# The layout in DRAM of attention scores that are read back onto all lanes

**Trace summary.** How to read it: one execution, slowest core, us unless ns; L and a number is a source line. 1 busy time by engine, 2 the same in 40 slices (tenths; PEclk the granted TensorE clock), 3 DMA queues, 4 the chain that set the end, 5 groups by cost and what they waited for, 6 DMA issues and landing times.

```text
span 1222.5 us, 41651 instructions
## 1 busy us (share of the span) xinstructions
PE 895.4 (73%) x19640; PEld 867.6 (71%) x19640; DVE 834.0 (68%) x1197; ACT 575.1 (47%) x314; POOL 158.7 (13%) x323
## 2 busy tenths in 40 slices
PE   4677775157387474874838747774899999999998
PEld 3677674156387473874738747774699999999998
DVE  5899987458388684887838888887544354344755
ACT  4777773457388383784837848874500000000000
POOL 1344440300000800008000070000000000000000
PEclk8888886578688686887867878877899999999999
DMA  8999972330401204014040030100000000000000
GB/s 291 396 414 412 418 320 47 83 49 3 70 3 25 49 3 64 10 19 55 4 61 12 19 55 3 42 3 2 1 2 2 2 2 2 1 2 2 10 14 14
DMA packets 53275, 91.20 MB, mean 75 GB/s; under 512 B 11248, under 2 KB 44272, under 8 KB 44784
## 3 DMA queue, kind: packets, MB, share of 16 engines
q1 hardware_dynamic: 52208, 88.35, 24.0%
q10 hardware_dynamic: 896, 0.20, 0.1%
HBM read 86.31 MB, written 2.23 MB: 72 GB/s over the span
## 4 chain that ended last, share of the span: by engine, by line
PE 44%; DVE 19%; ACT 15%; issue 13%; DMA 8%; ACTq 0%; POOL 0%; SPq 0%; DVEq 0%; POOLq 0%
PE bank L685 28%; ACT big L509 10%; PE bank L661 10%; DMA big<-in_adj_dram 7%; DVE big L918 6%; DVE big L774 6%; PE bank L668 4%; ACT mask L509 4%; DVE big L911 3%; DVE mask L911 2%; DVE rg L886 1%; DMA scratch_rows<-big 1%; PE bank L581 1%; PE bank L639 1%; PE bank L718 0%
## 5 line engine op out<-in xcount | busy, mean ns | idle before, releaser
L685 PEld LDWEIGHTS bank<-big,adj 128*128 128x128 fp8e4 x4096 | 337.9, 98 | 0.4 <-issue 0.2
L685 PE MATMUL bank<-big,adj 128*128 128x192 bf16 x4096 | 338.1, 246 | 0.0
L661 PE MATMUL bank<-aux,big 128*128 128x54 bf16 x5632 | 198.9, 194 | 179.6 <-issue 90.8
L509 ACT ACTIVATE big<-big,line 128x4096 fp8e4<-128x4096 f32 x68 | 256.1, 3794 | 156.8 <-PE bank L661 141.9
L661 PEld LDWEIGHTS bank<-aux,big 128*128 128x128 fp8e4 x5632 | 180.0, 102 | 187.8 <-issue 123.8
L911 DVE SCALAR_TENSOR_TENSOR big<-big,shifts,adj 128x1024 int32<-128x1024 int32 x136 | 182.7, 1360 | 60.1 <-ACT big L509 59.6
L668 PE MATMUL bank<-aux,adj 128*128 128x54 bf16 x4096 | 173.3, 198 | 14.2 <-issue 14.2
L509 ACT ACTIVATE mask<-big,line 128x4096 fp8e4<-128x4096 f32 x40 | 151.8, 3794 | 51.1 <-PE bank L661 50.9
L458 ACT ACTIVATE root<-stat,epsc 128x8 f32<-128x8 f32 (+2 forms) x21 | 6.3, 300 | 335.0 <-DVE stat L1040 257.1
L668 PEld LDWEIGHTS bank<-aux,adj 128*128 128x128 fp8e4 x4096 | 148.0, 103 | 14.6 <-issue 14.5
L615 PE MATMUL bank<-aux,big 128*128 128x64 bf16 x3072 | 117.3, 208 | 52.4 <-POOL aux L388 52.1
(11 more groups left out here) (155 smaller groups left out, 517.4 us busy)
## 6 DMA issues: line engine op xcount, KB each, us to landing
big<-in_adj_dram SPq DMA_DIRECT2D x64, 1024.0 KB, 7.5
big<-scratch_rows SPq DMA_DIRECT2D x7, 2048.0 KB, 28.1
big<-scratch_rows SPq DMA_DIRECT2D x4, 512.0 KB, 10.4
feat<-in_x_dram SPq DMA_DIRECT2D x2, 512.0 KB, 5.7
scratch_x<-big SPq DMA_DIRECT2D x4, 256.0 KB, 7.2
big<-scratch_x SPq DMA_DIRECT2D x1, 1024.0 KB, 4.9
out_dram<-feat SPq DMA_DIRECT2D x7, 128.0 KB, 2.0
scratch_rows<-big SPq DMA_DIRECT2D x4, 32.0 KB, 4.6
```

Of the source, the lines that this page charges most:

```text
L509: nc.scalar.activation(mask[k % RING].bitcast(FP8), s_row[e], ACT.Prelu, bias=line[:, 1, 2 * pr + e, k % T // 2:k % T // 2 + 1], scale=lin ...
L661: last = nc.tensor.matmul(bank[SUM_BANKS[e][it // PER_BANK]][:, c0:c0 + C3], m8[:, it * P:(it + 1) * P], g[:, jt, e, :, :].rearrange("p q ...
L685: last = nc.tensor.matmul(bank[SP_BANKS[it % ring]][:, 0:3 * F], adj8[:, jt, it * P:(it + 1) * P].bitcast(FP8), parts_of[:, w, jt, :, :].r ...
```

**Starting point.**

- median of 3 runs: 1225.28 us
- the profiled execution: 1224.29 us, of it span 1222.5 us
- busy: TensorE 895.4, VectorE 834.0, ScalarE 575.1, GpSimd 158.7 us
- adjacency load with layer 0: up to about 187 us
- scores, rows and start of the attention: 187 to 241 us
- the eight heads: 241 to 837 us
- layers 2 and 3: 837 us to the end
- chain that ended last: TensorE 44%, VectorE 19%, ScalarE 15%, issue 13%, DMA 8%
- DMA packets: 53275, 91.20 MB; 44272 of them under 2 KB

**Computes.**

```
feats   = (X @ W).reshape(-1, H, D)
a_self  = einsum('nhd,hd->nh', feats, att_self)
a_neigh = einsum('nhd,hd->nh', feats, att_neigh)
scores  = leaky_relu(a_self.T[:, :, None] + a_neigh.T[:, None, :], 0.2)
scores  = scores - 1e10 * (1 - A)
out     = relu(einsum('hij,jhd->ihd', softmax(scores), feats) + bias)
```

**Change tried.** The scratch `sc_rows` keeps its size, but its 512-byte rows (128 scores of one tile and head) change their order: before, row 8 t + h for tile t of 32; now, within a group of 8 tiles, all tiles of head 0, then all of head 1, and so on. The store writes the same 64 pieces of 512 bytes to other places. A head's row of 16 KB, which lay in 32 pieces of 512 bytes at a distance of 4 KB, lies now in 4 pieces of 4 KB at a distance of 32 KB, and every load is written in those pieces: a 2 MB load has 512 pieces instead of 4096. The order of SyncE's queue, all waits and all work on the other engines stay as they are.

```diff
-            s_of_head = sc_rows.rearrange("(t h) c -> h t c", h=H)
-            row_of_tiles = [row.rearrange("p (t c) -> p t c", c=P) for row in s_row]
+            s_of_tile = sc_rows.rearrange("(b h t) c -> b t h c", b=GROUPS, h=H)
+            s_of_head = sc_rows.rearrange("(b h t) c -> h b (t c)", b=GROUPS, h=H)
+            row_of_groups = [row.rearrange("p (b n) -> p b n", b=GROUPS) for row in s_row]
 
             def store_s(b):
                 sp.wait_ge(srow_copied, b + 1)
-                sp.dma_start(sc_rows[8 * H * b:8 * H * (b + 1), :], s_rows[:, b, :]).then_inc(srow_stored, 16)
+                sp.dma_start(s_of_tile[b], s_rows[:, b, :]).then_inc(srow_stored, 16)
 
             def load_s(b):
-                sp.dma_start(row_of_tiles[0][:, 8 * b:8 * b + 8, :], s_of_head[0:1, 8 * b:8 * b + 8, :].to_broadcast([P, 8, P]))\
+                sp.dma_start(row_of_groups[0][:, b:b + 1, :], s_of_head[0:1, b:b + 1, :].to_broadcast([P, 1, 8 * P]))\
                     .then_inc(row_loaded[0], 16)
...
-            sp.dma_start(row_of_tiles[1], s_of_head[1:2, :, :].to_broadcast([P, T, P])).then_inc(row_loaded[1], 16)
+            sp.dma_start(row_of_groups[1], s_of_head[1:2, :, :].to_broadcast([P, GROUPS, 8 * P])).then_inc(row_loaded[1], 16)
             for pr in range(1, PAIRS):
                 for e in range(2):
                     sp.wait_ge(row_free[e], 2 * pr)
-                    sp.dma_start(row_of_tiles[e], s_of_head[bass.ds(2 * pr + e, 1), :, :].to_broadcast([P, T, P])).then_inc(row_loaded[e], 16)
+                    sp.dma_start(row_of_groups[e], s_of_head[bass.ds(2 * pr + e, 1), :, :].to_broadcast([P, GROUPS, 8 * P])).then_inc(row_loaded[e], 16)
```

**Outcome.** Change in run time: -5.9%.

The changed kernel took 1153.03 us, median of four runs from 1151.39 to 1153.43, beside 1224.44 us of the kernel before in the same measurement: a ratio of 0.9413, 95% interval 0.9397 to 0.9429, 71 us faster. 1125 was forecast, with 1107 to 1163 as the range.

A forecast was written before the change was run, and what follows sets the result against it. The prediction took TensorE to be starved of instructions in seven stalls while 2 MB row loads run. Loads 86, head 0's row 14 and stores nothing made 100 us, from 1224.3 us profiled to 1125 us measured; range 1107 to 1163.

The forecast's parts named there:

- What bounds the kernel: In the heads, TensorE starves because its instructions do not get through while a row load runs; about 101 us.
- the seven stalls: TensorE's seven long "issue" waits inside runs of matmuls in the heads, about 101 us, expected to vanish.
- The inference from seven coincidences: Seven 2 MB loads beside seven TensorE stalls, with packet counts, taken to mean the loads keep instructions away; inferred, not shown.
- The 2 MB loads, time: Row loads for the heads behind head 0: landing in some 7 us instead of 28.1, near the adjacency's 412 GB/s.
- The 2 MB loads, reason: Supply of pieces or place read from holds row loads to 174 pieces a us; left open, short load chosen.
- I take 86: Gain in us from the seven vanished stalls in the heads, between VectorE's 84 and TensorE's 101.
- cover that goes: VectorE and ScalarE run ahead by the ring of six masks during a stall; that lead is lost.
- Head 0's row: Start of the heads: four parts landing in 3 to 4 us instead of 10.4, first matmul earlier, 14 us gained.
- The stores: Stores of 64 pieces of 512 bytes to scattered places, mostly beside the layer norm: no gain or cost taken.
- the loads are as slow as before: Rival: bytes from one place are the limit, 2 MB loads still take 28 us; 1225 us, chance 0.09.
- slower: Rival: byte rate stays and instructions get through less between longer pieces, each stall growing 9 us; 1277 us, chance 0.06.
- Half as good: Rival: 16 engines still meet at one place, a 2 MB load takes 14 us; 1159 us, chance 0.12.

The follow-up runs named there:

- the other distance: Kernel before's order with one empty row behind each tile's eight, so a head's 512-byte pieces stand 4608 bytes apart: 1153.44 us, 0.9422 of the kernel before.
- own pieces for each lane: Changed kernel with the seven 2 MB loads reading the adjacency matrix, 512-byte pieces 4 KB apart, different for each lane: 1160.31 us, one run.
- one piece: Changed kernel with scratch ordered by head, a row being 16 KB without a gap: 1147.14 us, 0.9357 of the kernel before.
- the kernel with the start alone: Changed kernel storing both layouts, 2 MB loads in old 512-byte pieces from the first scratch tensor: 1211.28 us, 0.9891 of the kernel before.
- the pair of kernels: GpSimd's combine and prepare between pairs of heads removed from both kernels: 1124.01 us from the changed kernel, 1224.97 us from the kernel before.

**Why the prediction came out as it did.**

- *What bounds the kernel*: the seven stalls were the row loads'. When the loads became short the stalls went, by four different edits (the change, the other distance, own pieces for each lane, one piece); with loads of 19.4 us they were 9.9 us at most, and when the loads stayed at 28.8 us the stalls stayed. The inference from seven coincidences held.
- *The 2 MB loads, time*: 9.7 us instead of 7. They move at 300 GB/s and not at the adjacency's 412. With 1.6 to 2.1 us that is left of three stalls this costs about 4 us in all (the later loads left out); the forecast's range had 14 for it.
- *The 2 MB loads, reason*: the prediction left open whether the supply of pieces or the place held them to 174 a us, and chose the short load because the idle engines did "not look held up by the reads themselves". The choice was right and that reading was not: 632 pieces a us are supplied when the pieces lie 4608 bytes apart. The idle share told that the engines were kept from working, not by what.
- *The step that failed*: "I take 86", by the lengths of the even heads behind it. The term measured 58. Heads 2, 4 and 6 were to last 66, 69 and 70 us and lasted 77.0, 76.7 and 72.6; with odd heads as before, 86 left 62 us for head 0, which lasted 70.4. Each length was VectorE's busy time of before, "with GpSimd at work beside it", and 5 us of idling. Both parts were too small. In head 2 the busy time is 66.6 us and not 61: before, GpSimd worked for 7.5 of the 7.9 us in which VectorE waited behind the first stall (411.07 to 418.93), and now its work, grown from 26.4 to 32.0 us, lies beside VectorE's. The idle time is 10.4 us and not 5; the earlier trace rows had a head without a stall, head 1, in which VectorE idles 10.4 of 61.9 us. GpSimd's work costs 29 us after the change and cost nothing before, which is the size of the miss. The prediction named the cover ("cover that goes") for the masks made ahead, and priced it for GpSimd at 3 us in head 0 alone.
- *A likeness by chance*: the change without GpSimd's work is worth 101 us, near the forecast's 100, but not for the forecast's reasons. By 55.5 us busy and 5 idle head 2 would have come to 60.5 there; it lasted 68.6, with 13.1 idle. The busy time that was to stay did not, and the idle time that was to go did not.
- *Head 0's row*: 14 forecast, 13.7 in the trace, 14 by the kernel with the start alone.
- *The stores*: priced at nothing; the first matmul came when forecast, so they cost nothing that shows.
- *The rivals*: the loads are as slow as before, and slower, fell with the 9.7 us. "Half as good" (1159 us) lies nearer to the result than the forecast, but for another reason: the loads took 9.7 us, not 14, and the rest went into the even heads. The range's upper end is a slip: 1159 and 2.5 make 1161.5, not 1163; nothing hangs on it.

The Trainium skill ("SBUF — State Buffer", section on SBUF's two separate sides) says that VectorE and GpSimd share a pair of ports under a lock held for a whole instruction, which VectorE needs in a two-port mode, or with two SBUF inputs against a GpSimd instruction that reads SBUF. The comparison's 2.92 us beside GpSimd against 2.34 alone, and the 2.9 against 1.27 of the shift and AND, which has two SBUF inputs, agree with a contest of that kind. That the lock is the cause no run here shows; the pair of kernels gives the price of GpSimd's work as a whole, 29 us.

The Trainium skill ("DMA: Bandwidth & Descriptors", latency and other measured facts) reports slow copies at row pitches of large powers of two, cured by padding, and calls a channel of the memory that all streams meet the unproved reason. Its pitches are 512 KiB to 8 MiB; here a slowness of like kind is seen at 4 KB, in loads whose lanes all read the same bytes, and 512 bytes of padding cured it (28.1 to 10.4 us). Why the tensor's place matters, and what in the memory it is, no run here shows.

**What to carry to other kernels.**

A slow broadcast load is not yet a load of too small pieces: look whether the DMA engines are busy, and try another distance of the pieces before another size. A load that no engine waits for can still cost its time, if instructions do not get through beside it; "issue" inside a run of matmuls that coincides with a load is the sign. And when a stall is removed, ask of each engine what it did during the stall: work that was free there, here GpSimd's, comes back beside the engine that is then the bound. Take an engine's busy and idle time from a stretch without stalls, with and without that work beside it.

**What was not expected of the hardware.**

Loads of 2 MB in 4096 pieces of 512 bytes, the same for all lanes and 4 KB apart, landed in 28.8 us from one scratch tensor and in 19.4 us from another in the same order. With pieces 4608 bytes apart such a load landed in 10.4 us. One of 128 pieces of 16 KB took 8.2 us.
